# Weight pieces of one output tile, first norm by halves, first scores by pairs, and a norm moved inside a projection

### What is the reference?

```python
x = x + 0.5 * ffn(layernorm(x))                      # ffn: ternary weights w1, w2, h1, h2, w3
x = x + block(layernorm(x))                          # block adds its own input to its attention
x = x + 0.5 * ffn(layernorm(x))

def ffn(x):
    h = silu(tlin(x, w1, s1)) * tlin(x, w2, s2)      # tlin: einsum('bsi,oi->bso', x, w) * s
    h = gelu(tlin(h, h1, sh1)); h = gelu(tlin(h, h2, sh2))
    return tlin(h, w3, s3)

def block(x):                                        # 16 heads of 64, causal linear attention
    x = x + attention(layernorm(x, g1, b1), Wq, Wk, Wv, Wo)
    return x + gelu(layernorm(x, g2, b2) @ Wf1) @ Wf2
# attention: phi = elu + 1 of queries and keys; cumulative sums of k v^T and of k; num / max(den, 1e-6)
# x: (4, 1024, 128) float32; hidden width 512
```

### What does the change do?

Five things are moved. The weights of the first layer come in four pieces of 256 columns (one gate tile and one value tile each) instead of two of 512, all four rounded by ScalarE, and the sum is taken from the upper bits of the rest after it has been made. The first norm of unit A goes by halves of 256 tokens, ahead of the statistics of unit B, and the first tile's products go by the same halves; fillers fall from 46 to 28. The scores of the first chunk go by pairs of heads, each waiting for its own query tile, and VectorE masks them ahead of the second chunk's keys. The left norm of the second residual is transposed two thirds into the second projection, and its statistics are started before the last outputs are split. The last product is accumulated in two banks, one for each tile of tokens, and these two tiles are stored by two queues. The inputs and the output of tokens are laid out by partition in memory. The diff is cut to its core; the functions named in it and not shown keep their work.

```diff
-    PIECES = [(0, FH), (FH, H1), (H1, H1 + 2 * FH), (H1 + 2 * FH, H2), (H2, H2 + 2 * FH), (H2 + 2 * FH, W3), (W3, WCOLS)]
+    PIECES = [(k * FH // 2, (k + 1) * FH // 2) for k in range(4)] + [(H1, H1 + 2 * FH), (H1 + 2 * FH, H2), (H2, H2 + 2 * FH), (H2 + 2 * FH, W3), (W3, WCOLS)]
...
-        HI_BY_ACT = (1,)
...
                 stacked_values(n)
-            for U in "LR":
-                sp.wait_ge(*done("added", ("W3", U)))
-                sp.dma_start(out.rearrange("(q p) d -> p q d", p=P)[:, half_tokens(U), :], x_tok[1][:, half_tokens(U), :])\
-                    .then_inc(out_done, 16)
-            sp.wait_ge(out_done, 32)
+            sp.wait_ge(*done("added", ("W3", "L")))
+            sp.dma_start(out.rearrange("p (q d) -> p q d", d=D)[:, half_tokens("L"), :], x_tok[1][:, half_tokens("L"), :]).then_inc(out_done, 16)
+            sp.wait_ge(*done("last_added", "last_added"))
+            sp.dma_start(out.rearrange("p (q d) -> p q d", d=D)[:, 2, :], x_tok[1][:, 2, :]).then_inc(out_done, 16)
+            sp.wait_ge(out_done, 48)
...
                 tokens = norm_tokens(i)
                 transposes(("T", i), [tokens[:, q, :] for q in range(WIDTH[i[-1]] // P)])
+            def first_norm(h):
+                pe.wait_ge(*done("xn_A", h))
+                transposes(("T", "A", h), [xn[0][:, q, :] for q in (2 * h, 2 * h + 1)])
+            def first_in_halves():
+                hi, lo = norm_parts("A")
+                to = {x: use((x, "A", 0)) for x in "gv"}
+                for h in range(2):
+                    own = slice(h * HALF, (h + 1) * HALF)
+                    pe.wait_ge(*done("lo_A", h))
+                    for x, w in (("g", W1), ("v", W2)):
+                        cols = slice(w, w + P)
+                        ins = two_or_three(to[x][:, own], 3, [(cols, hi[:, own], lo[:, own], None)])
+                        if h:
+                            ins.then_inc(*finished((x, "A", 0)))
...
-                            ins = nc.tensor.matmul(b[:, q * P:(q + 1) * P], x[:, k, q * P:(q + 1) * P], w[:, cols], start=(k == 0 and j == 0 and q == 0),
-                                                   stop=(k == KT - 1 and j == terms - 1), skip_group_check=True)
-                ins.then_inc(*finished(job))
+                            nc.tensor.matmul(rows[q], x[:, k, q * P:(q + 1) * P], w[:, cols], start=(k == 0 and j == 0), stop=False)
+                k = KT - 1
+                cols = slice(W3 + k * P, W3 + (k + 1) * P)
+                pe.wait_ge(*done("gelu_hi", ("H2", U, k)))
+                for x, w in ((hi, wh), (hi, wl))[:terms - 1]:
+                    for q in range(2):
+                        nc.tensor.matmul(rows[q], x[:, k, q * P:(q + 1) * P], w[:, cols], start=False, stop=False)
+                pe.wait_ge(*done(low_by(("H2", U, k)), ("H2", U, k)))
+                for q in range(2):
+                    nc.tensor.matmul(rows[q], lo[:, k, q * P:(q + 1) * P], wh[:, cols], start=False, stop=True).then_inc(*finished(("W3", q + 2)))
             def back(kind, U):
                 pe.wait_ge(*done("rows", (kind, U)))
...
                 for j in range(2):
                     pe.wait_ge(*done("keys_f", (n, j)))
-                pe.wait_ge(*done("phi", ("Q", PR - 1)))
+                if n == 0:
+                    to = [use(("S", n, h)) for h in range(2)]
+                    for p in range(PR):
+                        pe.wait_ge(*done("phi", ("Q", p)))
+                        for h in range(2):
+                            for m, rows in enumerate(pair_rows):
+                                ins = nc.tensor.matmul(to[h][pair_rows[1 - m], p * DH:(p + 1) * DH], kf[rows, p, h * DH:(h + 1) * DH],
+                                                       qf[rows, p, h * DH:(h + 1) * DH], start=True, stop=True)
+                            if p == PR - 1:
+                                ins.then_inc(*finished(("S", n, h)))
...
                     ins = nc.tensor.matmul(b, w, x, start=(k == 0), stop=(k == len(parts) - 1))
+                    if k == 2 * len(parts) // 3 - 1:
+                        between()
                 ins.then_inc(*finished(("proj", h)))
...
                     outputs_t(n)
                 unread(7, ("proj", 1))
-                projection(1)
-                norm("tL")
+                projection(1, lambda: norm("tL"))
+                unread(3, ("g", "L", 0))
                 rows(1)
...
             pe.wait_ge(*done("ident", "ident"))
-            unread(38, ("T", "A"))
-            norm("A")
-            unread(8, ("g", "A", 0))
+            unread(22, ("T", "A", 0))
+            first_norm(0)
+            unread(3, ("g", "A", 0))
+            first_norm(1)
+            unread(3, ("g", "A", 0))
             weights_ready((0,), 3)
-            first("A", 3, (0, 1))
+            first_in_halves()
+            weights_ready((1,), 3)
+            first("A", 3, (1,))
+            weights_ready((2,), 3)
+            first("A", 3, (2,))
+            weights_ready((3,), 3)
+            first("A", 3, (3,))
             norm("B")
-            weights_ready((1,), 3)
...
+            def high(k):
+                a, b = PIECES[k]
+                act.wait_ge(in_w[k], 16)
+                nc.scalar.copy(wh[:, a:b], w_raw[:, a:b]).then_inc(*step("w_hi_act", k))
...
             def low_sum(k):
                 a, b = PIECES[k]
-                act.wait_ge(in_w[k], 16)
-                nc.scalar.activation(bits_junk(k), low_bits(w_raw[:, a:b]), ACT.Copy, accum_out=rest_sum[:, k:k + 1]).then_inc(*step("sum_act", k))
+                if k < SUM_OF_LOW:
+                    act.wait_ge(*done("w_lo", k))
+                    bits = high_bits(wl[:, a:b])
+                else:
+                    act.wait_ge(in_w[k], 16)
+                    bits = low_bits(w_raw[:, a:b])
+                nc.scalar.activation(bits_junk(k), bits, ACT.Copy, accum_out=rest_sum[:, k:k + 1]).then_inc(*step("sum_act", k))
...
             act.wait_ge(*done("power", "power"))
             table(ACT.Silu)
+            high(0)
+            first_high(0)
+            first_high(1)
+            high(1)
             low_sum(0)
-            norm_high("A")
-            act.wait_ge(in_w[1], 16)
-            a, b = PIECES[1]
-            nc.scalar.copy(wh[:, a:b], w_raw[:, a:b]).then_inc(*step("w_hi_act", 1))
             low_sum(1)
+            high(2)
+            low_sum(2)
+            high(3)
+            low_sum(3)
             act.wait_ge(in_v, 16)
-            first("A", (lambda: low_sum(2), lambda: norm_high("B"), lambda: gated_high("A", 1), lambda: low_sum(4)))
-            first("B", (lambda: (gated_high("A", 3), low_sum(6)), lambda: None, lambda: (flag_value(), gated_high("B", 1))))
+            first("A", (lambda: None, lambda: None, lambda: (norm_high("B"), low_sum(5)), lambda: gated_high("A", 1)))
+            first("B", (lambda: low_sum(6), lambda: (gated_high("A", 3), low_sum(8)), lambda: (flag_value(), gated_high("B", 1))))
...
+            norm_high("tL")
             proj_rows(1)
-            norm_high("tL")
...
             gelu("H2", "R")
+            act.wait_ge(*done("last_added", "last_added"))
+            nc.scalar.dma_start(out.rearrange("p (q d) -> p q d", d=D)[:, 3, :], x_tok[1][:, 3, :]).then_inc(out_done, 16)
...
-            def stats(i):
+            def stats(i, between=lambda: None, ahead=lambda: None):
                 src = norm_source(i)
                 count = WIDTH[i[-1]] // P
                 for q in range(count):
                     ins = nc.vector.bn_stats(bst[i][:, q, :], src[:, q, :])
                 ins.then_inc(*step(f"stats_{i}", "parts"))
+                ahead()
                 dve.wait_ge(*done(f"stats_{i}", "parts"))
                 for q in range(count):
                     ins = nc.vector.bn_aggr(bag[i][:, q, :], bst[i][:, q, :])
                 ins.then_inc(*step(f"stats_{i}", "stats"))
+                between()
                 dve.wait_ge(*done(f"stats_{i}", "stats"))
                 for k, name in enumerate(ROOTS[i]):
...
+            def first_low(h):
+                own = slice(h * HALF, (h + 1) * HALF)
+                dve.wait_ge(*done("hi_A", h))
+                nc.vector.tensor_tensor(nl[0][:, own], bank(("T", "A", h), HALF), nh[0][:, own].bitcast(F32), ALU.subtract).then_inc(*step("lo_A", h))
             def normalise(i):
                 dve.wait_ge(*done(f"root_{i}", ROOTS[i][0]))
...
+            def last_added():
+                for q in (2, 3):
+                    dve.wait_ge(*done("pe_last", ("W3", q)))
+                    nc.vector.tensor_tensor(scaled_rows[:, q - 2, :], bank(("W3", q), P), s3_row[:, :], ALU.mult).then_inc(*step("scaled_rows", q))
+                dve.wait_ge(*done("scaled_rows", 3))
+                nc.vector.tensor_tensor(x_tok[1][:, 2:4, :], scaled_rows[:, :, :], x_tok[1][:, 2:4, :], ALU.add).then_inc(*step("last_added", "last_added"))
             def phi(job):
...
```

(147 more changed lines are left out.)

46 lines of the change are left out of this document (21 added, 25 removed).

### Where does the old version spend its time?

How to read it: one execution, slowest core, us unless ns; L and a number is a source line. 1 busy time by engine, 2 the same in 40 slices (tenths; PEclk the granted TensorE clock), 3 DMA queues, 4 the chain that set the end, 5 groups by cost and what they waited for, 6 DMA issues and landing times.

```text
span 174.5 us, 4177 instructions; the slowest of 8 cores (173.4 to 174.5 us)
## 1 busy us (share of the span) xinstructions
PE 164.8 (94%) x1641; PEld 140.4 (80%) x1641; DVE 123.4 (71%) x259; ACT 119.6 (69%) x238; POOL 67.0 (38%) x68
## 2 busy tenths in 40 slices
PE   6979999999999999999978999999999998999992
PEld 6968678888777777878767988998998887988991
DVE  0899999999547959956559697685496587258312
ACT  3168769698868699595997456449973167867870
POOL 2445699999653504124300000003240136355330
PEclk9999999999999999999999999999999999999999
DMA  6899940000000000000432703501400000000001
GB/s 115 200 304 287 361 139 0 0 2 0 0 4 0 0 0 0 4 0 16 112 92 47 166 6 74 117 0 25 101 4 4 0 6 0 0 0 4 30 2 34
DMA packets 7204, 9.83 MB, mean 56 GB/s; under 512 B 912, under 2 KB 4624, under 8 KB 7184
## 3 DMA queue, kind: packets, MB, share of 16 engines
q1 hardware_dynamic: 7184, 9.55, 20.6%
HBM read 6.11 MB, written 0.26 MB: 36 GB/s over the span
## 4 chain that ended last, share of the span: by engine, by line
PE 71%; ACT 10%; DVE 7%; issue 5%; DMA 3%; POOL 2%; POOLq 0%; SPq 0%; ACTq 0%
PE banks L653 20%; PE banks L606 13%; PE banks L620 8%; PE banks L599 7%; PE banks L741 6%; PE banks L802 5%; PE banks L784 5%; PE banks L823 4%; DMA x_tok<-in_x_own 3%; PE banks L708 2%; ACT ee L1010 1%; PE banks L594 1%; ACT rr L1012 1%; ACT fullLR L996 1%; DVE nh L1204 1%
## 5 line engine op out<-in xcount | busy, mean ns | idle before, releaser
L1517 POOL TENSOR_TENSOR alB<-fullAB,ahB 128x512 fp32r<-128x512 f32 x11 | 17.1, 1569 | 6.8 <-ACT ahB L997 5.6
L1517 POOL TENSOR_TENSOR alA<-fullAB,ahA 128x512 fp32r<-128x512 f32 x10 | 17.9, 1809 | 3.5 <-DVE ahA L1271 2.1
L1010 ACT ACTIVATE ee<-banks 128x512 f32<-128x512 f32 x24 | 14.7, 620 | 6.1 <-PE banks L606 4.4
L996 ACT ACTIVATE fullAB<-banks,sc 128x512 f32<-128x512 f32 x16 | 11.0, 690 | 5.9 <-PE banks L653 5.9
L1517 POOL TENSOR_TENSOR alL<-fullLR,ahL 128x256 fp32r<-128x256 f32 x13 | 9.5, 732 | 12.9 <-ACT ahL L997 9.6
L1316 DVE SCALAR_TENSOR_TENSOR kt<-ee,rr 128x512 f32<-128x512 f32 x16 | 10.8, 688 | 4.7 <-ACT rr L1012 4.6
L606 PE MATMUL banks<-wah,nh 128*128 128x512 f32 x32 | 13.5, 421 | 0.1
L1505 POOL TENSOR_TENSOR root_fL<-spread_fL,power 128x2 f32<-128x2 f32 x1 | 0.7, 726 | 32.6 <-DVE spread_fL L1182 32.6
L741 PEld LDWEIGHTS banks<-vt,kt 64*64 64x64 f32 (+1 forms) x352 | 11.5, 135 | 1.9 <-issue 1.1
L1012 ACT ACTIVATE rr<-banks 128x512 f32<-128x512 f32 x21 | 13.0, 619 | 0.0
L653 PE MATMUL banks<-ahA,wh 128*128 128x512 f32 x32 | 12.8, 400 | 0.2 <-issue 0.2
(11 more groups left out here) (216 smaller groups left out, 502.0 us busy)
## 6 DMA issues: line engine op xcount, KB each, us to landing
vs<-vt SPq DMA_DIRECT2D x16, 130.0 KB, 2.4
w_raw<-in_ternary SPq DMA_DIRECT2D x4, 512.0 KB, 9.3
a_raw<-in_attn SPq DMA_DIRECT2D x4, 512.0 KB, 14.1
w_raw<-in_ternary SPq DMA_DIRECT2D x3, 256.0 KB, 6.2
qo<-qf SPq DMA_DIRECT2D x3, 256.0 KB, 3.1
f_raw<-in_plain SPq DMA_DIRECT2D x1, 512.0 KB, 16.1
x_tok<-in_x_prefix SPq DMA_DIRECT2D x1, 256.0 KB, 3.7
x_tok<-in_x_own SPq DMA_DIRECT2D x1, 256.0 KB, 5.1
```

The costliest lines, as they stand in the source:

```text
L996: nc.scalar.activation(kept_full(job), src, ACT.Gelu, **scale).then_inc(*step("gelu_full", job))
L1010: nc.scalar.activation(ee[k % NE][:, :], bank(job), ACT.Exp).then_inc(*step("exp", job))
L1517: nc.gpsimd.tensor_tensor(al[U][dst(kind)][:, m, :], kept_full(job), ah[U][dst(kind)][:, m, :].bitcast(F32), ALU.subtract).then_inc(*step( ...
```

### What were the times without the change?

| | |
|---|---|
| Median of 3 runs | 176.0 us (175.66 to 176.59) |
| Profiled execution, its own time | 176.31 us |
| Span of that execution, slowest core | 174.5 us (all cores 173.4 to 174.5) |
| Granted TensorE clock, mean of a core | 0.993 to 1.0 |
| Busy: PE, PEld, DVE, ACT, POOL | 94%, 80%, 71%, 69%, 38% of the span |
| Chain that ended last, by engine | PE 71%, ACT 10%, DVE 7%, issue 5%, DMA 3%, POOL 2% |

### What happened to the run time?

New time over old: 1.0222, so slower.

The changed kernel takes 180.1 us (median of 4 runs, 179.85 to 180.26) against 176.2 us before (175.66 to 176.59): a ratio of 1.0222 with a 95% interval of 1.0190 to 1.0254, 3.9 us slower. In the profiled execution the spans of the cores now lie between 176.2 and 178.3 us (173.4 to 174.5 before), and no core keeps the full clock on average (0.978 to 0.990).

What follows compares the result with a forecast made beforehand. The prediction took TensorE (busy 94%) to bound the kernel nearly everywhere the change acts, so its waits count. Terms 0.3 + 1.5 + 0.1 + 0.3 = 2.2 us won gave 173.8 us, range 172.2 to 175.5 us.

Steps and rivals of the forecast that it cites:

- The products start near 8 us, the first gate stays near 12.2 us, TensorE then runs out of banks: First layer: products start near 8 us instead of 11.13, first gate still near 12.2 us, banks run out after about three tiles.
- The stage wins 0.3 us: First layer: most of the earlier product start should not survive; estimate for the stage 0.3 us won.
- two sums on VectorE: First layer: VectorE carries its two long sums between gates ahead of the flag product, which stood at 21.85 us.
- The strongest way to the other side: First layer's gates and sums push the flag product a microsecond later, query copy holds the outputs where they were: 177.0 us.
- Scores by pairs, 1.5 us: First attention chunk: with the second chunk's keys behind them the masks end about 1.5 us earlier; 1.5 us taken.
- the copy of the queries: First attention chunk: named as what holds the masks, which can end about 1.5 us earlier.
- The 1.9 us for TensorE: First scores, 1.91 us long after a 1.03 us wait: by pairs nearly all fit into the wait, worth about 1.9 us.
- Left norm, 0.1 us: Second projection: 0.3 us off the wait ending at 139.36 us, but the right half's rows come no earlier: 0.1 us.
- end, 0.3 us: Kernel's end: first tile multiplied before the second is finished, perhaps 0.2 us; two smaller stores, 0.1 us.

### Why was the prediction wrong?

The forecast was 173.8 us, 2.2 us faster; measured were 180.1 us, 3.9 us slower.

The main cause: the change puts side work of ScalarE and VectorE, which TensorE does not wait for at that point, ahead of what it does wait for. ScalarE makes four sums of weights, each of which needs a rest from VectorE, ahead of its first gate, where before it made two from the weights as loaded; and VectorE comes out of the first layer 4.1 us late with an order that leaves low parts of unit A's second hidden layer behind 13 us of other work. Moving the four sums between the gates took 2.3 us of the 3.9 us back (177.77 us); making the low parts ahead of the 2.3 us for the rest of the key weights took 1.4 us back alone (178.67 us); both together gave 174.68 us, 0.81% faster than before the change, so the order of this side work accounts for the whole loss. Together they bring back 1.7 us more than the two alone: either alone leaves one of the waits (1.8 us for a bank, or 2.1 us for the low parts), and in all but one of those executions also cores whose clock fell, and the slowest core sets the time. The one execution with the sums moved in which no core's clock fell took 176.81 us, 2.1 us more than with both moves, which is the length of the wait for the low parts.

- *The products start near 8 us, the first gate stays near 12.2 us, TensorE then runs out of banks.* Right in each of these: 7.84 us, 12.22 us, and waits of 0.6, 1.4 and 1.8 us for banks and for unit B's norm.
- *The stage wins 0.3 us.* This is the term that failed inside the first layer: it loses 1.8 us on the slowest core (first hidden product at 25.62 us instead of 23.81). The forecast saw that the first gate would stay where it was and took the early products as merely lost; with the four sums of ScalarE moved between the gates the first hidden product comes by 23.16 us at the latest, so their place costs some 2.5 us there. The forecast named two sums on VectorE without a price; they stood between the gates before as well; with them left out the kernel still took 179.49 us. New between the third and fourth gated product of unit A is a rounding, which took 1.79 us while GpSimd was at work, where roundings of this size had taken 0.68 to 0.69 us between the gates before: with the sum behind it 2.99 us, of which TensorE stood still for 1.78 us. The strongest way to the other side, the flag a microsecond later, named the place but half the size: the flag came 2.15 us later. The 177.0 us given for that adds one microsecond to the time before and leaves out the 0.4 us counted for the left norm and the end.
- *What the first layer ends with is all that it passes on.* This step was never written down: what the first layer does to VectorE was put at nothing behind the flag, and it is the larger miss: with the low clock behind it, 3.2 us of the 5.0 us by which TensorE is late at the end of unit A's last layer. The forecast followed TensorE to the flag and stopped there. VectorE's own lateness was 4.1 us (its rests of weights start at 33.18 us instead of 29.05 us), over twice the 1.8 us of TensorE, and the distance it had kept to the low parts of the second hidden layer was smaller than that. TensorE waited 2.1 us for them in unit A's last layer. Of the 4.1 us, 2.7 us stand at the start of the last gated product (27.26 us instead of 24.53 us); the rest comes with three small operations on scales, made before at 12.99 us ahead of the first gated product, and now from 27.93 to 29.51 us behind the last one. No run put these three back.
- *The clock.* No term of the forecast has it. Each core of the profiled execution fell to the lower level (1.2 instead of 2.4 GHz) once, for 3 to 4 us and on one core for about 7 us: one core at 16 to 20 us, three between 22 and 30 us, four between 48 and 54 us. Six intervals of 0.43 us and one of 0.59 us, where 0.23 us is usual, are 1.5 us on the slowest core. With the low parts made in time, cores whose clock fell were about 2 us longer than those whose clock did not. In the changed kernel the four cores with an early fall have spans of 176.2 to 177.4 us, the others 177.7 to 178.3 us: on three of these four TensorE came so late that it waited 0 to 0.4 us for the low parts instead of 2.1 to 2.2 us.
- *Scores by pairs, 1.5 us.* Right at the place it was counted, and too much for the end. The outputs of the first chunk come 1.6 us earlier against the keys just ahead of them (86.52 to 95.27 us before, 91.23 to 98.38 us after), and the second mask waits 0.25 us for the copy of the queries, which the forecast named as the limit. The 1.9 us for TensorE were too many: the scores start 1.1 us earlier against these keys (1.53 us behind their start instead of 2.66), so the wait of 1.03 us is gone, but the scores still take 1.91 us. And the second chunk's keys, which VectorE used to make around the scores, now stand with a scaling of rows between the masks and the division of the outputs; about 0.6 us go back there (from the first output to the second chunk's scores 4.53 us instead of 3.92). With the first layer alone put back to what it was, the kernel took 175.36 us: all later parts together saved 0.9 us of the 1.9 us counted for them.
- *Left norm, 0.1 us, and end, 0.3 us.* Little of either is to be seen. The left half's first products start 0.4 us earlier against the projection (3.93 us behind its start instead of 4.32), but the right half's rows, on which the next norm hangs, are added 4.21 us behind that start against 4.18 us before. From the last pair of products to the last store 1.28 us pass instead of 1.34 us, since both tiles are still added in one operation; from the store's issue to the end of the span it is 2.2 us, with one queue or two.

What is not settled: which pauses bring the clock down. Waits of 2.1 to 2.2 us for the low parts were followed by the low level on four of the five cores that had them in the changed kernel, and on none of eight in the profiled execution with ScalarE's sums moved. The Trainium skill, page "TensorE: Matmul & The Clock Gate", section "What's actually happening", says that the array's clock is gated to one of two levels by its recent activity, and that the moment varies from run to run; the rows agree, with product intervals of 0.23 and 0.43 us and cores that fell at different places in one execution.

### What carries over to other kernels?

When a change lets TensorE start earlier, follow every helper engine to the point where it is next needed, not TensorE to the end of the stage: here VectorE was 4.1 us late where TensorE was 1.8 us late, and the bill came some 20 us behind the first layer. Work without a near reader (sums for a flag, rests for a later layer) belongs behind the operations that free banks or feed the next product, on each engine; moving two such pieces turned 3.9 us lost into 1.5 us won with the same work. A pause of TensorE can cost more than its length, as the products behind it may run at half the clock for a few microseconds.

### What did the runs show of the hardware?

A rounding of 128x1024 values from float32 took 0.68 to 0.69 us on VectorE where it began ahead of GpSimd's operation or between two, and 1.79 us where it began inside a row of three; a product of two 128x4 tiles took 0.16 us before the change, while GpSimd was idle, and 1.21 us after it, inside GpSimd's work. The Trainium skill, page "Advanced Engine Details and Errata", section "VectorE Performance Modes", says that VectorE's second port to the on-chip memory is shared with GpSimd, so that GpSimd's instructions and those VectorE instructions that use both ports block each other; the durations of the rounding agree with that, though no run took GpSimd's work away. The small product thus took about a microsecond longer, while two operations beside it with a single tile as input, inside GpSimd's work as well, took 0.27 and 0.14 us (0.16 and 0.14 us before).
